# New slots for the pieces around a recurrent scan, a new GpSimd order, and ten filler blocks left out

## What was changed

All entries of `PLANS` get new slots. `read_step`, which stood at slot 3 of each step, gets slots of its own. GpSimd's order changes. `keep_busy` is gone from "first" (three blocks), "tail" (four) and "zero" (three). Two waits are added: `raw_shift` waits until the group's patches have been turned, and the first `up` matmul waits for its inputs as the first `gate` matmul does. The core of the diff, with the tables cut:

```diff
-READ_AT = 3
     "image": dict(
-        shrink=(1, 2, 3, 5, 7, 7, 7, 7), turn=(8, 8, 9, 13, 13, 13, 13, 14), attend=(16, 16), average=(17, 21),
-        embed=(17, 17, 17, 20, 21, 23, 23, 24, 25, 25, 28, 28), turn_fx=(30, 30), ffn_gate=(34, 38, 39, 42, 46, 50),
...
-        tok_shift=(27, 34), ln_stats=(35,), ln_shift=(37,), raw_shift=(27,), x_low_part=(43,), ffn_product=(37, 41,
-        43, 46, 53, 55), y_copy=(2,), xT_copy=(8, 8, 9, 12, 12, 12, 12, 15), fx_apply=(26, 27, 28, 28),
-        fxT_copy=(30, 30), tok_normalise=(26, 34), ln_apply=(34,), xaT_copy=(36,), x_copy=(39,), gate_silu=(48,),
-        ffn_silu=(33, 37, 39, 43, 46, 50), act_high_part=(37, 40, 40, 46, 50, 53), normalise=(38, 39, 49, 49, 51,
-        52, 53), residual=(19,)),
+        read=(0, 12, 18, 29, 33, 42, 51), shrink=(2, 2, 4, 5, 6, 6, 8, 8), turn=(8, 9, 10, 10, 11, 12, 13, 16),
+        attend=(16, 16), average=(18, 20), embed=(18, 19, 19, 20, 21, 22, 24, 24, 26, 27, 28, 28), turn_fx=(31,
+        32), ffn_gate=(35, 36, 39, 40, 47, 53), ffn_up=(35, 39, 42, 46, 51, 53), turn_xa=(38,), project=(40, 41,
...
+        ln_shift=(37,), raw_shift=(30,), x_low_part=(45,), ffn_product=(38, 41, 46, 47, 53, 55), y_copy=(0,),
+        xT_copy=(8, 8, 8, 10, 10, 12, 12, 17), fx_apply=(22, 24, 25, 29), fxT_copy=(31, 31), tok_normalise=(27,
+        38), ln_apply=(35,), xaT_copy=(36,), x_copy=(41,), gate_silu=(48,), ffn_silu=(35, 36, 37, 39, 49, 53),
+        act_high_part=(36, 46, 48, 50, 53, 55), normalise=(28, 28, 28, 29, 42, 47, 49), residual=(19,)),
     "text": dict(
...
+        read=(0, 13, 21, 29, 36, 41, 53), shrink=(3, 4, 6, 8, 10, 15, 19, 20), attend=(23, 24), turn_fx=(39,
     "first": dict(
...
-        normalise=(33, 36, 39, 39, 39, 43, 49), clear_banks=(55,), sum_c=(36,), read_scale=(55,), b_split=(5, 9, 9,
-        14, 18, 39), c_pair=(3,), clear_stage=(52,), diag_half=(51,), keep_busy=(52, 54, 55)),
+        raw_shift=(55,), normalise=(36, 48, 49, 49, 49, 55, 55), clear_banks=(43,), sum_c=(25,),
+        read_scale=(48,), b_split=(0, 0, 1, 3, 6, 8), c_pair=(6,), clear_stage=(11,), diag_half=(49,)),
     "tail": dict(
...
-        ffn_silu=(20, 30, 34, 37, 39, 39), act_high_part=(32, 37, 38, 42, 50, 50), residual=(3,), act_low_tail=(53,
-        53, 53, 54, 55, 55), keep_busy=(2, 20, 21, 26)),
+        ffn_silu=(42, 42, 47, 47, 53, 55), act_high_part=(43, 51, 51, 55, 55, 55), residual=(0,),
+        act_low_tail=(39, 44, 50, 52, 53, 55)),
     "zero": dict(
...
-        average=(18, 29), bias_part=(46, 49, 50, 52, 52, 54), normalise=(6, 24, 24, 32, 36), bias_add=(53,),
-        keep_busy=(0, 0, 4)),
+        average=(8, 9), bias_part=(14, 22, 31, 35, 49, 54), normalise=(3, 13, 28, 30, 31), bias_add=(45,)),
...
             def raw_shift():
                 dve.wait_ge(raw_rstd, r + 1)
+                if pre and image:
+                    dve.wait_ge(turned_ps, (g + 1) * 8)
...
             def ffn(k, which):
-                if k == 0 and which == 0:
+                if k == 0:
                     pe.wait_ge(fxT_done, (q + 1) * 4)
...
                     drive(slot)
-                    if slot % CHUNKS == READ_AT and slot >= CHUNKS:
-                        read_step(slot // CHUNKS - 1, s, steps)
-                    elif slot == READ_AT and due(s):
-                        read_step(STEPS - 1, s - 1, STEPS)
+                    for k in parts_at(plan, "read", slot):
+                        if k:
+                            read_step(k - 1, s, steps)
+                        elif due(s):
+                            read_step(STEPS - 1, s - 1, STEPS)
```

More of the change, by code:

```diff
@@ L67 @@
     "image": dict(
-        shrink=(1, 2, 3, 5, 7, 7, 7, 7), turn=(8, 8, 9, 13, 13, 13, 13, 14), attend=(16, 16), average=(17, 21),
-        embed=(17, 17, 17, 20, 21, 23, 23, 24, 25, 25, 28, 28), turn_fx=(30, 30), ffn_gate=(34, 38, 39, 42, 46, 50),
-        ffn_up=(34, 38, 42, 44, 50, 52), turn_xa=(37,), project=(39, 39, 46, 48), finish=(8, 11), raw_patch=(10, 10,
-        11, 11, 11, 12, 12, 12, 12, 14, 14, 14, 16, 16), raw_means=(17,), raw_deviation=(21,), raw_variance=(23,),
-        res_stats=(20,), res_variance=(22,), res_shift=(27,), fx_low_part=(34, 34), tok_stats=(26, 32),
@@ L73 @@
-        tok_shift=(27, 34), ln_stats=(35,), ln_shift=(37,), raw_shift=(27,), x_low_part=(43,), ffn_product=(37, 41,
-        43, 46, 53, 55), y_copy=(2,), xT_copy=(8, 8, 9, 12, 12, 12, 12, 15), fx_apply=(26, 27, 28, 28),
-        fxT_copy=(30, 30), tok_normalise=(26, 34), ln_apply=(34,), xaT_copy=(36,), x_copy=(39,), gate_silu=(48,),
-        ffn_silu=(33, 37, 39, 43, 46, 50), act_high_part=(37, 40, 40, 46, 50, 53), normalise=(38, 39, 49, 49, 51,
-        52, 53), residual=(19,)),
-    "text": dict(
[L79 to L84, removed]
@@ L85 @@
-    "last": dict(
[L86 to L90, removed]
-    "first": dict(
[L92 to L97, removed]
-        normalise=(33, 36, 39, 39, 39, 43, 49), clear_banks=(55,), sum_c=(36,), read_scale=(55,), b_split=(5, 9, 9,
-        14, 18, 39), c_pair=(3,), clear_stage=(52,), diag_half=(51,), keep_busy=(52, 54, 55)),
@@ L100 @@
-    "second": dict(
[L101 to L108, removed]
@@ L109 @@
-    "tail": dict(
-        shrink=(3, 8, 10, 10, 12, 12, 12, 19), attend=(10, 11), turn_fx=(22, 23), ffn_gate=(39, 41, 44, 54, 55, 55),
-        ffn_up=(39, 42, 48, 54, 55, 55), finish=(0, 15), res_stats=(3,), res_variance=(14,), res_shift=(27,),
-        fx_low_part=(37, 38), ffn_product=(42, 47, 50, 52, 54, 55), fx_apply=(4, 4, 9, 11), fxT_copy=(18, 18),
-        ffn_silu=(20, 30, 34, 37, 39, 39), act_high_part=(32, 37, 38, 42, 50, 50), residual=(3,), act_low_tail=(53,
-        53, 53, 54, 55, 55), keep_busy=(2, 20, 21, 26)),
+        read=(0, 12, 18, 29, 33, 42, 51), shrink=(2, 2, 4, 5, 6, 6, 8, 8), turn=(8, 9, 10, 10, 11, 12, 13, 16),
@@ new lines @@
+        attend=(16, 16), average=(18, 20), embed=(18, 19, 19, 20, 21, 22, 24, 24, 26, 27, 28, 28), turn_fx=(31,
+        32), ffn_gate=(35, 36, 39, 40, 47, 53), ffn_up=(35, 39, 42, 46, 51, 53), turn_xa=(38,), project=(40, 41,
+        47, 48), finish=(8, 11), raw_patch=(9, 10, 11, 11, 11, 11, 12, 12, 12, 13, 14, 16, 16, 16),
+        raw_means=(19,), raw_deviation=(22,), raw_variance=(25,), res_stats=(22,), res_variance=(23,),
+        res_shift=(25,), fx_low_part=(35, 35), tok_stats=(26, 32), tok_shift=(28, 39), ln_stats=(33,),
@@ new lines @@
+        ln_shift=(37,), raw_shift=(30,), x_low_part=(45,), ffn_product=(38, 41, 46, 47, 53, 55), y_copy=(0,),
+        xT_copy=(8, 8, 8, 10, 10, 12, 12, 17), fx_apply=(22, 24, 25, 29), fxT_copy=(31, 31), tok_normalise=(27,
+        38), ln_apply=(35,), xaT_copy=(36,), x_copy=(41,), gate_silu=(48,), ffn_silu=(35, 36, 37, 39, 49, 53),
+        act_high_part=(36, 46, 48, 50, 53, 55), normalise=(28, 28, 28, 29, 42, 47, 49), residual=(19,)),
+    "text": dict(
+        read=(0, 13, 21, 29, 36, 41, 53), shrink=(3, 4, 6, 8, 10, 15, 19, 20), attend=(23, 24), turn_fx=(39,
+        39), ffn_gate=(43, 45, 46, 48, 50, 51), ffn_up=(44, 45, 46, 48, 50, 51), turn_xa=(26,), project=(28, 28,
+        30, 31), finish=(13, 22), res_stats=(32,), res_variance=(32,), res_shift=(34,), fx_low_part=(43, 43),
+        ln_stats=(23,), ln_shift=(25,), x_low_part=(39,), ffn_product=(45, 47, 49, 50, 52, 54), y_copy=(0,),
+        fx_apply=(32, 33, 36, 36), fxT_copy=(39, 39), ln_apply=(23,), xaT_copy=(25,), x_copy=(28,),
+        gate_silu=(31,), ffn_silu=(41, 43, 45, 47, 49, 51), act_high_part=(44, 46, 47, 49, 51, 52),
+        residual=(32,)),
@@ new lines @@
+    "last": dict(
+        read=(1, 11, 19, 28), shrink=(0, 3, 5, 7, 8, 15, 15, 16), attend=(22, 26), turn_fx=(34, 37),
+        ffn_gate=(38, 43, 49, 51, 52, 54), ffn_up=(41, 45, 49, 51, 53, 54), finish=(15, 19), res_stats=(41,),
+        res_variance=(43,), res_shift=(43,), fx_low_part=(44, 44), ffn_product=(45, 50, 50, 53, 53, 55),
+        y_copy=(1,), fx_apply=(32, 32, 33, 36), fxT_copy=(36, 37), ffn_silu=(37, 38, 44, 45, 49, 55),
+        act_high_part=(38, 44, 47, 54, 55, 55), residual=(40,), y_next=(40,)),
@@ new lines @@
+    "first": dict(
+        turn=(0, 0, 0, 0, 0, 2, 4, 5), embed=(0, 4, 6, 8, 11, 12, 12, 12, 13, 13, 16, 17), weight_turn=(0, 0, 0,
+        0), weight_copy=(7, 11, 17, 33), xT_copy=(0, 1, 3, 7), first_copy=(0, 1, 3, 8), tok_stats=(15, 42),
+        tok_centre=(22, 26), tok_affine=(26, 31), tok_shift=(45,), tok_normalise=(34,), ln_stats=(33,),
+        ln_shift=(37,), ln_apply=(13,), ln_apply_first=(39,), turn_xa=(24,), xaT_copy=(22,), project=(25, 39,
+        42, 50), x_copy=(29,), x_low_part=(52,), gate_silu=(41,), raw_patch=(11, 11, 16, 16, 24, 25, 29, 31, 33,
+        34, 35, 37, 38, 38), raw_means=(42,), average=(27, 40), raw_deviation=(43,), raw_variance=(44,),
+        raw_shift=(55,), normalise=(36, 48, 49, 49, 49, 55, 55), clear_banks=(43,), sum_c=(25,),
+        read_scale=(48,), b_split=(0, 0, 1, 3, 6, 8), c_pair=(6,), clear_stage=(11,), diag_half=(49,)),
@@ new lines @@
+    "second": dict(
```

(46 more changed lines are left out.)

## What the kernel has to compute

```python
# x: (32, 3, 224, 224), txt: (32, 77, 256)
h = patch_embed(x)                    # 16x16 patches, layernorm over 768, matmul to 256, layernorm: 196 tokens
h = concatenate([h, txt], axis=1)     # 273 tokens
# attention replaced by a scan over every second token of rmsnorm(layernorm(h)):
xz = einsum('bld,ed->ble', x_sub, w_in) + b_in ; x_proj, gate = split(xz, 2)
def step(h, xt):                      # h: (32, 256, 64)
    h = tanh(h * A + xt[:, :, None] * Bm)
    return h, h @ c_sum + Dv * xt
out = ys * silu(gate) ; out = einsum('bld,ed->ble', out, w_out) + b_out ; out = repeat(out, 2, axis=1)[:, :L]
h = h + out
h = h + ffn(layernorm(h))             # silu(gate) * up, hidden 768, integer weights / 127
```

## The kernel as it stood

| | |
|---|---|
| Median of three runs | 1350.34 us (1347.21 to 1351.81) |
| Span of the profiled execution | 1347.8 us |
| TensorE busy | 1203.9 us, 89% |
| VectorE busy | 1066.3 us, 79% |
| ScalarE busy | 982.1 us, 73% |
| GpSimd busy | 423.5 us, 31% |
| The profiled chain by engine | PE 31%, issue 26%, POOL 18%, DVE 8%, ACT 7%, DMA 7% |

### Its profile

The page is one execution under the profiler, slowest core; times in us unless marked ns, Lnnn a source line. Parts: engine busy times, 40 slices in busy tenths (PEclk is TensorE's granted clock), DMA queues, the critical chain, the costliest instruction groups (busy, mean ns, idle before and its releaser), DMA issues.

```text
span 1347.8 us, 26044 instructions
## 1 busy us (share of the span) xinstructions
PE 1203.9 (89%) x7217; PEld 642.2 (48%) x7217; DVE 1066.3 (79%) x2423; ACT 982.1 (73%) x1944; POOL 423.5 (31%) x435
## 2 busy tenths in 40 slices
PE   6678898999999999999999999999999899998977
PEld 4434445454545464646464646464444444444435
DVE  4697888887878887888888878777888888887843
ACT  2357596969696969696969696968778788787752
POOL 6413152525252525252525252514121221321220
PEclk9779899999999999999999999999999999999989
DMA  7411414141414141414141414212322322322210
GB/s 173 130 28 36 102 49 103 49 102 49 101 49 101 49 101 49 101 49 101 49 101 49 101 49 101 62 47 63 82 72 66 104 56 79 93 65 61 63 43 27
DMA packets 154814, 99.60 MB, mean 74 GB/s; under 512 B 129072, under 2 KB 143536, under 8 KB 153424
## 3 DMA queue, kind: packets, MB, share of 16 engines
q1 hardware_dynamic: 151120, 97.58, 28.4%
q10 hardware_dynamic: 3648, 1.46, 0.5%
HBM read 58.39 MB, written 40.60 MB: 73 GB/s over the span
## 4 chain that ended last, share of the span: by engine, by line
PE 31%; issue 26%; POOL 18%; DVE 8%; ACT 7%; DMA 7%; SPq 2%; POOLq 1%; ACTq 0%; DVEq 0%
PE Y L1390 8%; PE U L1380 6%; POOL xT_act L1309 4%; DVE U L827 4%; DMA y_scr<-y_fx 4%; PE P L1560 3%; PE P L1561 3%; POOL rawn L1288 3%; PE P L1576 2%; ACT h L1093 2%; POOL raw_s L1256 2%; PE P L1577 2%; DMA yT<-y_scr 2%; POOL tok L1301 2%; POOL tok L1304 2%
## 5 line engine op out<-in xcount | busy, mean ns | idle before, releaser
L827 DVE TENSOR_TENSOR U<-h,a_col 128x512 f32<-128x512 f32 x1096 | 708.9, 690 | 145.6 <-ACT h L1093 138.9
L1093 ACT ACTIVATE h<-U 128x512 f32<-128x512 f32 x1096 | 609.2, 608 | 200.4 <-PE U L1380 198.5
L1380 PE MATMUL U<-x_diag,b_st 128*128 128x512 f16 x1096 | 363.1, 386 | 51.4 <-DVE U L827 49.8
L1390 PE MATMUL Y<-h,read_st 128*32 128x512 f32 x2192 | 268.7, 608 | 0.7 <-ACT h L1093 0.7
L1380 PEld LDWEIGHTS U<-x_diag,b_st 128*128 128x128 f16 x1096 | 104.1, 99 | 250.6 <-DVE U L827 198.4
L1309 POOL TENSOR_TENSOR xT_act<-act,xT_act 128x448 f16<-128x448 f32 x114 | 117.4, 1038 | 242.5 <-ACT xT_act L1202 242.5
L1456 PE MATMUL P<-tok_w,xT_act 128*112 128x256 f32 x648 | 158.7, 385 | 0.8 <-ACT xT_act L1117 0.8
L1456 PEld LDWEIGHTS P<-tok_w,xT_act 128*112 128x112 f32 x648 | 116.9, 181 | 31.5 <-ACT xT_act L1117 1.1
L1390 PEld LDWEIGHTS Y<-h,read_st 128*32 128x32 f32 x2192 | 57.8, 110 | 133.7 <-issue 117.0
L1576 PE MATMUL P<-down_w,xT_act 128*112 128x256 bf16 (+1 forms) x480 | 114.8, 277 | 5.9 <-POOL xT_act L1309 4.2
L1577 PE MATMUL P<-down_w,xT_act 128*112 128x256 bf16 (+1 forms) x480 | 113.7, 275 | 0.0
(11 more groups left out here) (165 smaller groups left out, 1469.1 us busy)
## 6 DMA issues: line engine op xcount, KB each, us to landing
raw<-in_x SPq DMA_DIRECT2D x42, 448.0 KB, 6.1
gate_scr<-gate_o SPq DMA_DIRECT2D x20, 448.0 KB, 2.5
gate_in<-gate_scr SPq DMA_DIRECT2D x20, 448.0 KB, 7.6
tok_scr<-tok SPq DMA_DIRECT2D x19, 448.0 KB, 3.1
res<-tok_scr SPq DMA_DIRECT2D x19, 448.0 KB, 3.7
out<-res SPq DMA_DIRECT2D x76, 112.0 KB, 2.3
x_diag<-scan_scr SPq DMA_DIRECT2D x312, 16.0 KB
x_diag<-scan_scr SPq DMA_DIRECT2D x304, 12.0 KB
```

Source lines behind the costliest of these rows:

```text
L827: dve.tensor_tensor(U[bank_of(slot)][:, :].rearrange("p (l b) -> p l b", b=B), h[:, (slot - CHUNKS) % RING, :].rearrange("p (l b) -> p l b ...
L1093: sc.activation(h[:, slot % RING, :], U[bank_of(slot)][:, :], ACT.Tanh, scale=1.0 / U_SCALE).then_inc(squashed, 1)
L1380: pe.matmul(U[bank_of(slot)][:, :], b_st[:, c, :], x_diag[:, c, :, t * B:t * B + B], start=False, stop=True, skip_group_check=True).then_i ...
L1390: mm = pe.matmul(Y[c4 * 32:c4 * 32 + 32, :], read_st[:, t, half, :], h[:, (t * CHUNKS + half * RG + c4) % RING, :], start=(t == 0 and half ...
```

## Measured

The edit saved 4.2% of the run time.

The kernel after takes 1293.49 us (median of four runs, 1292.36 to 1293.79) against 1351.07 us for the kernel before measured beside it (median of four): a ratio of 0.9582, 95% interval 0.9565 to 0.9598, about 57 us less.

The account below looks back on a forecast made before the run. The prediction took TensorE to bound the scan bodies. From 1350.3 us it took 9 (moves), 3 (head fillers) and 4 (tail fillers), and added 4 (clock): 1338 us, range 1310 to 1364.

Parts of the forecast that it names:

- What bounds the bodies: Scan bodies: TensorE is the limit, busy 62.26 of 67 us (image), 50.93 of 55 (text); only about 80 us idle winnable.
- the net of all moves: Scan bodies: all slot moves together win 0.5 us in each of 18 bodies, 9 us.
- the copy of Y: Scan bodies: with read and copy at slot 0, ScalarE's 2.3 us wait shrinks, against perhaps half a microsecond of TensorE.
- The rival: Scan bodies: too-early slots stall engines and reach TensorE, 1 us more in each of 18, giving 1368 us; slower 0.29.
- The fillers: Head and tail: leaving out filler matmuls wins 3 us of 5.3 in the head and 4 of about 7 in the tail.
- The clock: Head: without the early fillers the embedding behind them may run at the lower clock level, about 4 us lost.

## Review

### Why the time fell more than four times as far as predicted

The main cause of the measured outcome: the image bodies got a table whose slots fit one another, and TensorE waits less in them. With the image table and GpSimd's order of the image bodies alone, the kernel took 1317.53 us against 1350.12, and its 12 image bodies took 770.5 us, where the whole change has 771.0 and the kernel before 804.8. Over two such bodies TensorE's idle time is 9.7 us in the kernel before and 5.1 in the kernel after, at full clock, and its busy time fell by 0.9. The text bodies (12.2 us) and the first scan body (10.8 us) add the rest.

- **What bounds the bodies.** The prediction took TensorE as the limit, with some 80 us of idle time in the scan bodies as all that an order can win. This held in the steady bodies: the image bodies became 2.8 us shorter each, 2.3 of it idle time, and the text bodies, whose TensorE work is the same (48.84 and 48.97 us busy in one body of each kernel), went from 52.9 to 51.6 us in the steady ones.
- **How much of the idle time comes back.** This is the step that failed. The prediction put the net of all moves at 0.5 us a body over 18 bodies, 9 us; the copy of Y was the only move that it looked at, and no sum leads to the 0.5. Measured: 2.8 us in an image body and 2.0 in a text body, 46 us, plus a body that the sum had no term for. The first scan body, which also holds the first groups' embedding and the turning of FFN weights, stood at 72.9 us with 57.3 us of TensorE work, an idle rest of 15.6 us where a steady body has 4.9. It fell by 10.8 us, 7 of them idle time; the rest is that its matmuls kept TensorE busy for 53.6 us instead of 57.3, at a mean granted clock of 0.90 instead of 0.87. With its table alone it fell by 7.2.
- **The copy of Y.** The prediction held that moving the read and the copy to the body's first slot is a net gain. In the table it belongs to it is: the first eight slots of an image body take 8.05 us with it and 9.08 with the old slots, and ScalarE waits 1.4 us instead of 3.2. But as a separate cause it fails: the new read and copy slots put alone into the image bodies of the kernel before made it 50 us slower (ratio 1.037). The same was true of the FFN slots alone, 131 us slower (1.097), and of the kernel after with only its reads and copy put back, 92 us slower than it. No value belongs to a moved piece by itself.
- **The rival.** The strongest way to the other side was that a slot that is too early makes its engine wait and that this reaches TensorE, at 1 us a body. The mechanism is real, and in mixed tables it is far larger than that: with the new read slots alone an image body is 4.2 us longer than before, with the new FFN slots alone 10.8, and with the old reads in the new table 7.6 longer than after. The whole table has less such waiting than the old one, so the sign that the rival gave the change was wrong.
- **The fillers.** The prediction counted 7 us won by leaving them out, 3 in the head and 4 in the tail. Wrong in sign: with all ten blocks left out and the tables else as before the kernel took 1353.0 us against 1349.2 (ratio 1.0023, interval 1.0008 to 1.0038). The chain of waits named them because they were TensorE's last work before the scan. Behind the first two of the three in the head it still had to wait: left out, they leave a wait of 6.57 us, where another kernel with the same head and the fillers has 3.45 us of fillers and 3.12 us of waiting. Blocks 3.54 and 1.73 us long on that chain were worth nothing. In the tail, where it counted 4 us, the last body and the tail took 81.9 us without them against 82.1. Where the 3 us lost went is open.
- **The clock.** The 4 us that it was to cost were put at the early embedding. That did not happen: with the fillers left out alone, its blocks of twelve matmuls at 27 to 34 us take 2.77 us each at a granted clock of 1.00, as before. The clock is lower elsewhere, 0.50 instead of 0.76 from 65 to 75 us. In the whole change the last body and the tail run at 0.88 against 0.95 and became longer, 83.4 against 82.1 us; but with the fillers left out alone they took 81.9 us at 0.93, so the longer tail comes with the new slots. TensorE waits there for ScalarE's y_fx, 7.0 us after the whole change, 4.9 with the fillers alone left out, and 0.6 before.

The idle time that the table won was in uneven steps. Step 4 of an image body (slots 32 to 39) took 11.45 us and step 5 took 6.58; now they take 8.72 and 8.68, and what left step 4 is the first half of the projection on TensorE (slots 39, 39 to 40, 41) and, on ScalarE, the copy of its result (39 to 41) and two `normalise` pieces (38, 39 to 28). That pair of steps won 0.6 us and step 0 won 1.05 of the 2.8. Which single moves carry the rest stays open.

### What to carry to other kernels

In a program where every engine runs a fixed list and the lists meet at semaphores, judge an order only as a whole: a part of a good order in a bad one can cost nearly four times what the whole wins (129 us against 34 in the image bodies). Size the possible gain by the busiest engine's idle time, stage by stage (the untidy first body had 15.6 us of it, a steady body 4.9), and do not take a tenth of it for granted: when all lists changed together here, 46 of the some 80 us in the image and text bodies came back. A stage that runs below full clock can give back busy time too, as the first body did. Matmuls on the chain of waits are not worth their length if what follows them waits for something else anyway.

### What the hardware did that I had not expected

A wait of TensorE can be paid twice. With the old reads in the new table, TensorE was busy for 0.51 us of 2 and its granted clock fell to 0.50; the sixteen matmuls of the read behind it took 3.64 us instead of 1.92. In two image bodies of that kernel 7.2 of the 17.1 us lost were a longer busy time of the same matmuls, at a mean clock of 0.96. In the bodies of the kernels before and after, with 9.7 and 5.1 us idle in two bodies, the clock stayed at 1.00: idle time in short pieces cost no clock there.

Filler matmuls kept the clock up and bought no time that shows. From 65 to 70 us, where the scan begins, the granted clock was 0.85 to 1.00 in the five kernels with them and 0.50 in the three without; yet the first tanh came at 66.2 us with them and at 66.3 us without, in two executions whose input projection started at 50.5 and 50.3 us.
